# Wide attention: three single-pass products of halves in place of full fp32 products, with the projections moved within a unit

**Profiler page.** How to read it: one execution, slowest core, us unless ns; L and a number is a source line. 1 busy time by engine, 2 the same in 40 slices (tenths; PEclk the granted TensorE clock), 3 DMA queues, 4 the chain that set the end, 5 groups by cost and what they waited for, 6 DMA issues and landing times.

```text
span 1737.3 us, 29999 instructions
## 1 busy us (share of the span) xinstructions
PE 1377.3 (79%) x9690; PEld 1017.3 (59%) x9690; DVE 834.0 (48%) x2160; ACT 701.7 (40%) x1711; POOL 363.8 (21%) x389
## 2 busy tenths in 40 slices
PE   1559859999789999999999759769999379995880
PEld 0449726665466666666666559636666146664770
DVE  5452245663544555555455442255554345536542
ACT  0014315455246666665675314324444125451110
POOL 1335433410100000000000035432310100001646
PEclk9869969999889999999999869989999679995895
DMA  3325534330200000000011025533321133220552
GB/s 119 91 53 168 153 107 114 108 106 13 88 1 4 4 0 3 3 0 3 3 37 28 25 77 159 139 88 96 87 70 35 39 92 84 80 66 25 145 138 69
DMA packets 107529, 118.14 MB, mean 68 GB/s; under 512 B 17445, under 2 KB 85049, under 8 KB 106793
## 3 DMA queue, kind: packets, MB, share of 16 engines
q1 hardware_dynamic: 81176, 92.51, 18.0%
q0 software_dynamic: 7488, 15.35, 4.2%
q10 hardware_dynamic: 18768, 9.05, 1.8%
HBM read 84.08 MB, written 33.46 MB: 68 GB/s over the span
## 4 chain that ended last, share of the span: by engine, by line
PE 47%; DVE 14%; ACT 14%; issue 13%; DMA 4%; POOL 4%; SPq 2%; DVEq 1%; ACTq 0%; POOLq 0%
ACT shared L2401 7%; PE scores L701 7%; PE probs_ps L713 5%; ACT attn_work L2424 4%; PE probs_ps L1526 3%; PE probs_ps L1529 3%; PE mixed L1542 3%; PE scores L1506 3%; PE scores L1508 3%; PE scores L2234 2%; DVE shared L2347 2%; PE misc L2274 2%; POOL w_up L1117 2%; DVE wide_neg_max L2336 2%; PE misc L2220 2%
## 5 line engine op out<-in xcount | busy, mean ns | idle before, releaser
L1747 DVE TENSOR_REDUCE attn_neg_max<-scores 128x4 f32<-128x1024 f32 (+1 forms) x192 | 214.8, 1132 | 180.8 <-PE scores L1508 121.7
L1877 ACT ACTIVATE shared<-probs_ps 128x512 f32<-128x512 f32 (+1 forms) x384 | 195.9, 562 | 146.9 <-PE probs_ps L1529 144.2
L2401 ACT ACTIVATE shared<-scores,wide_neg_max 128x384 f32<-128x384 f32 x256 | 151.8, 593 | 162.2 <-DVE wide_neg_max L2336 125.3
L1529 PE MATMUL probs_ps<-attn_q,attn_k_own 128*128 128x256 f32 (+1 forms) x768 | 193.4, 362 | 0.0
L231 POOL TENSOR_SCALAR ln_var<-ln_mv 128x2 f32<-128x2 f32 (+2 forms) x41 | 9.4, 229 | 822.6 <-DVE ln_mv L223 800.6
L1100 POOL DMA_INDIRECT w_up<-moe_table_x,table_lists x138 | 132.3, 959 | 147.5 <-issue 69.6
L2336 DVE TENSOR_REDUCE wide_neg_max<-scores 128x1 f32<-128x384 f32 x256 | 130.6, 552 | 51.0 <-PE scores L2237 50.2
L1529 PEld LDWEIGHTS probs_ps<-attn_q,attn_k_own 128*128 128x128 f32 x768 | 144.5, 195 | 11.9
L701 PE MATMUL scores<-xnt_stage,w_up 128*128 128x256 f32 x552 | 136.6, 392 | 3.3 <-DVE xnt_stage L916 2.1
L1508 PE MATMUL scores<-attn_k_own,attn_q 128*128 128x512 f32 x256 | 135.5, 597 | 0.0
L1035 ACT ACTIVATE shared<-scores,xnt 128x256 f32<-128x256 f32 x184 | 72.4, 473 | 120.3 <-PE scores L701 120.2
(11 more groups left out here) (274 smaller groups left out, 2338.0 us busy)
## 6 DMA issues: line engine op xcount, KB each, us to landing
w_up<-in_l_up SPq DMA_DIRECT2D x69, 256.0 KB, 2.5
attn_q<-attn_rows_q SPq DMA_DIRECT2D x48, 256.0 KB
attn_rows_k<-attn_work SPq DMA_DIRECT2D x96, 96.0 KB, 1.9
attn_k_own<-attn_rows_k SPq DMA_DIRECT2D x192, 48.0 KB
attn_rows_q<-attn_work SPq DMA_DIRECT2D x96, 96.0 KB, 1.9
moe_table_y<-w_up ACTq DMA_DIRECT2D x69, 128.0 KB
w_down<-in_l_down SPq DMA_DIRECT2D x2, 2048.0 KB, 8.4
attn_work<-in_l_mask SPq DMA_DIRECT2D x8, 512.0 KB, 3.7
```

The costliest lines, as they stand in the source:

```text
L1529: ins = nc.tensor.matmul(heads[:, i, seen], self.m.k_own[:, s, g, 2 * pair + i, kt * P:(kt + 1) * P], self.m.q[:, s, g, seen], start=False ...
L1747: nc.vector.tensor_reduce(self.m.neg_max[:, qt, :, g], scores, AX.X, ALU.max, negate=True).then_inc(self.scores_drained.sem, 1)
L1877: nc.scalar.activation(out, scores, ACT.Exp, scale=float(1 / np.sqrt(HD))).then_inc(self.probs_drained.sem, 1)
L2401: nc.scalar.activation(self.probs[:, p % 2, n, :], k.scores[:, n, 0:S + MEM], ACT.Exp, bias=self.neg_max[:, p % 2, n:n + 1], accum_out=sel ...
```

**Starting point.**

- median of 3 runs: 1745.01 us
- profiled execution, own time: 1739.11 us
- its span in the trace: 1737.3 us
- mean granted TensorE clock: 0.909
- busy share: PE, DVE, ACT, POOL: 79%, 48%, 40%, 21%
- wide attention, about 485 to 925 us; in 503 to 860 us: PE, DVE, ACT busy: 329.2, 195.4, 228.8 us
- granted clock in 503 to 860 us: 1.00
- the chain that ended last, by engine: PE 47%, DVE 14%, ACT 14%, issue 13%

**Task.**

```python
q = (queries @ wq_w + wq_b).reshape(B, S, H, DK).transpose(0, 2, 1, 3)
k_proj = keys @ wk_w + wk_b
v_proj = values @ wv_w + wv_b
k_ext = jnp.concatenate([k_proj, jnp.broadcast_to(mk, (B, MEM, H * DK))], axis=1)
v_ext = jnp.concatenate([v_proj, jnp.broadcast_to(mv, (B, MEM, H * DV))], axis=1)
...
scores = jnp.einsum('bhsd,bhtd->bhst', q, k) / jnp.sqrt(jnp.float32(DK))
attn = jax.nn.softmax(scores, axis=-1)
out = jnp.einsum('bhst,bhtd->bhsd', attn, v)
out = out.transpose(0, 2, 1, 3).reshape(B, S, H * DV)
return out @ wo_w + wo_b
```

**Change tried.** Each fp32 operand of the scores and of the q and k projections is kept as two float32r tiles, a high half (ScalarE writes it, rounded) and a low half (VectorE subtracts the high half from the value). A product is the sum of three float32r matmuls: high by high, high by low, low by high. The halves live in attn_q and attn_k_own, which the narrow attention needs again afterwards, so GpSimd restores attn_k_own's zeros and ones before the next narrow attention, and the DMA queue waits for it. The projection of the next q and k moves from behind the third transpose to behind the first score tile; on ScalarE its eviction moves from behind the fourth exponential to behind the first, and the low halves on VectorE come between the second and the third maximum. The next context is loaded twice, once into a slot of its own, from which its halves are made. The projection of the values and everything behind the scores stays fp32.

```diff
+    def clear_own(self, pool, order):
+
+        nc = self.core.nc
+        order.mark(nc.gpsimd.memset(self.k_own[:].bitcast(F32), 0.0))
+        order.wait()
+        for i in range(GH):
+            ins = nc.gpsimd.memset(self.k_own[i * Q32:i * Q32 + 1, :, :, i, :].bitcast(F32), 1.0)
+            if i < GH - 1:
+                order.mark(ins)
+        order.wait()
+        return ins
+
...
     def gpsimd(self, pool, order):
         k, nc = self.k, self.k.nc
+        if self.own_cleared:
+            self.m.clear_own(pool, order).then_inc(self.own_cleared.sem, 1)
+            pool.wait_ge(*self.own_cleared(1))
+            apart(pool, k)
...
         sp.wait_ge(*self.m.zeroed(1))
+        if self.own_cleared:
+            sp.wait_ge(*self.own_cleared(1))
+            apart(sp, k)
...
         self.mixed_t = work[:, 0:8]
-        self.q, self.key = work[:, 8:10], work[:, 10:12]
+        halves = memory.q[:].rearrange("p s g n -> p (s g) n").rearrange("p (w s h) n -> p w s h n", w=2, s=2)
+        self.q, self.key = halves[:, 0], halves[:, 1]
+        own = memory.k_own[:].rearrange("p s g i n -> p (s g i n)")
+        self.w_halves = own[:, 0:4096].rearrange("p (w h f n) -> p w h f n", w=2, h=2, n=P)
+        self.mem_halves = own[:, 4096:6144].rearrange("p (h f n) -> p h f n", h=2, n=P)
+        self.x_halves, self.ctx_halves = (own[:, at:at + 2 * S].rearrange("p (h n) -> p h n", h=2) for at in (6144, 6144 + 2 * S))
...
-    def xnt(self, b):
-        return self.k.xnt[:, bass.ds(b * S, S)]
+    def t_terms(self, out, first, second):
+
+        nc = self.k.nc
+        nc.tensor.matmul(out, first[0], second[0], start=True, stop=False)
+        nc.tensor.matmul(out, first[0], second[1], start=False, stop=False)
+        return nc.tensor.matmul(out, first[1], second[0], start=False, stop=True)
 
     def t_qk(self, pe, b, p, n):
 
+        k, nc = self.k, self.k.nc
+        pe.wait_ge(*self.misc_drained(n))
+        if p == 0:
+            pe.wait_ge(*self.ctx_lo(b + 1))
+        self.t_terms(k.misc[:, 0:S], [self.w_halves[:, 0, h, p, :] for h in range(2)],
+                     [self.x_halves[:, h, :] for h in range(2)])
+        self.t_terms(k.misc[:, S:2 * S], [self.w_halves[:, 1, h, p, :] for h in range(2)],
+                     [self.ctx_halves[:, h, :] for h in range(2)]).then_inc(self.misc_full.sem, 1)
+
+    def t_v(self, pe, b, p, n):
         k, nc = self.k, self.k.nc
         pe.wait_ge(*self.misc_drained(n))
         if p == 0:
             pe.wait_ge(*self.ctx_loaded(16 * (b + 1)))
-        nc.tensor.matmul(k.misc[:, 0:S], self.wq[:, p, :], self.xnt(b), start=True, stop=True)
-        nc.tensor.matmul(k.misc[:, S:2 * S], self.wk[:, p, :], self.ctx_t, start=True, stop=True)\
-            .then_inc(self.misc_full.sem, 1)
-
-    def t_v(self, pe, p, n):
-        k, nc = self.k, self.k.nc
-        pe.wait_ge(*self.misc_drained(n))
...
-        for j, r in enumerate(heads):
-            nc.tensor.matmul(k.scores[:, 2 * qt + j, 0:S], self.q[r, p % 2, qt * P:(qt + 1) * P],
-                             self.key[r, p % 2, :], start=True, stop=True)
-        for j, r in enumerate(heads):
-            nc.tensor.matmul(k.scores[:, 2 * qt + j, S:S + MEM], self.q[r, p % 2, qt * P:(qt + 1) * P],
-                             self.mem_k[r, p, :], start=True, stop=True).then_inc(self.scores_full.sem, 1)
+        terms = ((0, 0), (0, 1), (1, 0))
+        for n, (a, c) in enumerate(terms):
+            for j, r in enumerate(heads):
+                nc.tensor.matmul(k.scores[:, 2 * qt + j, 0:S], self.q[r, p % 2, a, qt * P:(qt + 1) * P],
+                                 self.key[r, p % 2, c, :], start=(n == 0), stop=(n == 2))
+        for n, (a, c) in enumerate(terms):
+            for j, r in enumerate(heads):
+                ins = nc.tensor.matmul(k.scores[:, 2 * qt + j, S:S + MEM], self.q[r, p % 2, a, qt * P:(qt + 1) * P],
+                                       self.mem_halves[r, c, p, :], start=(n == 0), stop=(n == 2))
+                if n == 2:
+                    ins.then_inc(self.scores_full.sem, 1)
 
...
             self.t_scores(pe, b, p, 0)
+            if not (end and last):
+                self.t_qk(pe, *self.after_unit(b, p), self.use(b, p, "qk"))
             if back:
                 self.t_transpose(pe, *self.before_unit(b, p), 0)
             self.t_scores(pe, b, p, 1)
             if back:
                 for kt in range(1, NK2):
                     self.t_transpose(pe, *self.before_unit(b, p), kt)
-            if not (end and last):
-                self.t_qk(pe, *self.after_unit(b, p), self.use(b, p, "qk"))
             if back:
                 self.t_mix(pe, *self.before_unit(b, p))
             if not (end and last):
-                self.t_v(pe, (p + 1) % self.PAIRS, self.use(b, p, "v"))
-            if p == 5 and not last:
+                self.t_v(pe, *self.after_unit(b, p), self.use(b, p, "v"))
+            if p == 6 and not last:
                 self.t_xnt(pe, b + 1, self.use(b, p, "xnt"))
...
-    def v_max(self, dve, b, p):
+    def v_max(self, dve, b, p, qt):
         k, nc, u = self.k, self.k.nc, self.PAIRS * b + p
-        for n in range(4):
+        for n in (2 * qt, 2 * qt + 1):
             dve.wait_ge(*self.scores_full(4 * u + n + 1))
             nc.vector.tensor_reduce(self.neg_max[:, p % 2, n:n + 1], k.scores[:, n, 0:S + MEM], AX.X, ALU.max,
...
+    def v_qk(self, dve, b, p):
+
+        k, nc = self.k, self.k.nc
+        dve.wait_ge(*self.qk_hi(self.PAIRS * b + p + 1))
+        for out, ps, bias in ((self.q, k.misc[:, 0:S], self.bias[:, 2, p:p + 1]),
+                              (self.key, k.misc[:, S:2 * S], self.bias[:, 1, p:p + 1])):
+            ins = nc.vector.scalar_tensor_tensor(out=out[:, p % 2, 1, :], in0=ps, scalar=bias,
+                                                 in1=out[:, p % 2, 0, :].bitcast(F32), op0=ALU.add, op1=ALU.subtract)
+        ins.then_inc(self.misc_drained.sem, 1)
+
+    def v_xnt(self, dve, b):
+        k, nc = self.k, self.k.nc
+        dve.wait_ge(*self.x_hi(b + 1))
+        nc.vector.tensor_tensor(self.x_halves[:, 1, :], k.misc[:, 0:S], self.x_halves[:, 0, :].bitcast(F32), ALU.subtract)\
+            .then_inc(self.misc_drained.sem, 1)
+
+    def v_ctx(self, dve, b):
+        nc = self.k.nc
+        dve.wait_ge(*self.ctx_hi(b + 1))
+        nc.vector.tensor_tensor(self.ctx_halves[:, 1, :], self.ctx_stage, self.ctx_halves[:, 0, :].bitcast(F32), ALU.subtract)\
+            .then_inc(self.ctx_lo.sem, 1)
+
+    def v_weights(self, dve):
+        nc = self.k.nc
+        for n, (w, out) in enumerate(((self.wq, self.w_halves[:, 0]), (self.wk, self.w_halves[:, 1]),
+                                      (self.mem_k, self.mem_halves))):
+            dve.wait_ge(*self.w_hi(n + 1))
+            nc.vector.scalar_tensor_tensor(out=out[:, 1], in0=w, scalar=1.0 if n else 1.0 / 8, in1=out[:, 0].bitcast(F32),
+                                           op0=ALU.mult, op1=ALU.subtract).then_inc(self.w_lo.sem, 1)
+
...
-            self.v_max(dve, b, p)
+            self.v_max(dve, b, p, 0)
+            if not (end and last):
+                self.v_qk(dve, *self.after_unit(b, p))
+            self.v_max(dve, b, p, 1)
             self.v_normalise(dve, order, b, p)
             if not (end and last):
                 self.v_values(dve, (p + 1) % self.PAIRS, self.use(b, p, "v"))
+            if p == 6 and not last:
+                self.v_xnt(dve, b + 1)
+                self.v_ctx(dve, b + 1)
...
+        self.v_weights(dve)
+        self.v_ctx(dve, 0)
+        self.v_xnt(dve, 0)
+        self.v_qk(dve, 0, 0)
         self.v_values(dve, 0, 2)
...
-        nc.scalar.activation(self.xnt(b), k.misc[:, 0:S], ACT.Copy).then_inc(self.misc_drained.sem, 1)
+        nc.scalar.activation(self.x_halves[:, 0, :], k.misc[:, 0:S], ACT.Copy).then_inc(self.x_hi.sem, 1)
+
+    def s_ctx(self, act, b):
+        act.wait_ge(*self.ctx_staged(16 * (b + 1)))
+        self.k.nc.scalar.activation(self.ctx_halves[:, 0, :], self.ctx_stage, ACT.Copy).then_inc(self.ctx_hi.sem, 1)
+
+    def s_weights(self, act):
+        nc = self.k.nc
+        for n, (w, out) in enumerate(((self.wq, self.w_halves[:, 0]), (self.wk, self.w_halves[:, 1]),
+                                      (self.mem_k, self.mem_halves))):
+            nc.scalar.activation(out[:, 0], w, ACT.Copy, scale=1.0 if n else 1.0 / 8).then_inc(self.w_hi.sem, 1)
 
     def s_qk(self, act, p, n):
 
         k, nc = self.k, self.k.nc
         act.wait_ge(*self.misc_full(n + 1))
-        nc.scalar.activation(self.q[:, p % 2, :], k.misc[:, 0:S], ACT.Identity, scale=1.0 / 8,
-                             bias=self.bias[:, 2, p:p + 1])
-        nc.scalar.activation(self.key[:, p % 2, :], k.misc[:, S:2 * S], ACT.Identity, bias=self.bias[:, 1, p:p + 1])\
-            .then_inc(self.misc_drained.sem, 1)
+        nc.scalar.activation(self.q[:, p % 2, 0, :], k.misc[:, 0:S], ACT.Identity, bias=self.bias[:, 2, p:p + 1])
```

(45 more changed lines are left out.)

**Predicted.** The prediction took a ring through VectorE and ScalarE in the wide attention to bound the kernel. It summed 1745 + 34 for 64 units + 13 for the other terms to 1792, said 1790 us, range 1766 to 1808.

**Effect.** New time over old: 1.0346, so slower.

| | before | after |
|---|---|---|
| median us (lowest to highest) | 1742.39 (1737.26 to 1746.83) | 1803.45 (1797.3 to 1805.72) |
| ratio, 95% interval | | 1.0346 (1.0304 to 1.0388) |
| span of the profiled run | 1737.3 | 1795.1 |

The kernel is 61 us slower. From the page after: the clock in 40 slices, and the costliest group that is new (line, engine, operation, count, then busy us, mean ns, and idle before it).

What follows compares the result with a forecast made beforehand.

Steps and rivals of the forecast that it cites:

- the main term: Wide attention: the longer round was to add some 34 us over 64 units.
- the chain it named: Wide attention: values, maxima, four exponentials with three probability evictions between, normalise, values; 6.40 us without TensorE, 7.33 after.
- a ring through VectorE and ScalarE: Wide attention unit: values, maxima, exponentials, normalise, values close the round although TensorE looks full; 6.40 us without TensorE.
- 0.39 us of free room: Wide attention unit: VectorE waits only 0.39 us for the scores, so without TensorE 6.40 us would remain.
- The ring grows by 0.93 to 7.33 us: Between first and fourth exponential: 3.12 us becomes 4.05 with two evictions and two low halves; unit 0.53 us longer.
- 34 us in 64 units: Wide attention: each of 64 units 0.53 us longer than today, some 34 us in all.
- Splitting x and context at seven batch ends: Making the halves of the next x and context at seven batch ends was to cost 4 us.
- Splitting the weights and the first low halves: Once, between normalised x and first projection: three VectorE passes of 1024 columns plus first low halves, 5 us.
- Clearing the borrowed tile: GpSimd clearing of 6.9 and 7.3 us, mostly beside the experts' last tiles; 4 us delay at the next attention.
- The strongest way to faster: Wide attention: TensorE is the limit, low halves overlap exponentials, unit 5.9 us, about 1700 us; faster by over 0.5%: 0.10.

**Why the prediction was right, and where it was not.**

The kernel went from 1742.39 to 1803.45 us (ratio 1.0346, 1.0304 to 1.0388). The forecast was 1790 us, slower, with 1766 to 1808 as its range. Direction and range held; the main term was too large, another far too small, and the chain it named was one of two.

A unit here is one batch and one pair of heads, from one eviction of the values to the next; a plain one holds no work of a batch's end or of the layer norm. The main cause, shown: the change moves two things within the unit. The projection of the next q and k now stands ahead of TensorE's first transpose and second score tile. It shares one bank with the values, so everything behind it on TensorE waits until VectorE has evicted the values, and ScalarE waits for that TensorE work. And ScalarE's evictions of q and k now stand between the first and the fourth exponential. With these moves alone, in full fp32, the plain unit rose from 6.79 to 7.29 us and the kernel from 1745.82 to 1792.42 us. The three terms are not what lengthens a plain unit: with them it takes 7.12 us.

A second cause comes on top: the granted clock of TensorE, which before was 1.00 from 494 us to the last batch. By the lengths of like units with and without it, the lower clock cost some 17 us of the profiled execution, 13.5 us at six of the seven batch ends and 3.2 us at two output projections.

- *The round is closed by a ring through VectorE and ScalarE, not by TensorE's busy time, and moving work into that ring makes it longer.* Right as a way of reading. The trace before had VectorE starting the maxima 0.81 us after the values' eviction started, and now it is 0.34: the wait for scores, which the forecast counted as 0.39 us of free room and which was 0.47, was used up first.
- *The ring grows by 0.93 to 7.33 us: two evictions, two low halves and a maximum in series.* The unit takes 7.12 us. This step failed in its reason. It left TensorE out. Taking the low halves out of the unit changed nothing (7.12 us), and taking ScalarE's evictions out changed nothing either (7.12 us). Only when the projection also stood behind the second transpose, and the low halves behind the fourth maximum, did the unit fall, to 6.32 us; with the evictions back in that late order it took 7.06 us. So a ring through ScalarE's evictions is real and takes 7.06 us, not 7.33: 6.32 and 0.74 for the evictions. The low halves add nothing to it. In the changed kernel the third exponential starts 0.69 us after the third maximum, where the first starts 0.58 us after its own, so the way through the low halves ends about 0.1 us too early to matter. The longer chain, by 0.06 us, runs through TensorE.
- *34 us in 64 units.* At 0.33 us each the plain part is 21 us. Three units in eight of a batch (output projection, layer norm's statistics, its scaling) rose by 0.39 to 0.42 us more than that, 8.5 us in all, which the forecast didn't have. That the vanished wait of VectorE had hidden such work is argued from the trace; with ScalarE's evictions gone the layer norm's two units were plain ones again.
- *Splitting x and context at seven batch ends: 4 us.* The term that was most mis-sized. The last two units of these seven batches grew by 23.1 us together, 18.5 of them beyond the plain growth. The transposes of x waited for the values' eviction, which they share a bank with; TensorE was idle for 1.33 us instead of 0.62, and in six of seven cases the granted clock then fell from 1.00 to 0.50, from 2.4 to 1.2 GHz, in five of them for some 7 us. Where it stayed at 1.00 the unit took 8.89 us, in those five 11.39 or 11.40. With the transposes in the bank of the mixed values they did not wait, the clock held at every batch end, the unit took 7.8 us and the kernel 1777.88 us, some 25 us less: 21 us of it at the batch ends, 3 us at the output projection. The Trainium skill, TensorE: Matmul & The Clock Gate, section "What's actually happening", says that the clock is set by how busy the engine has been of late. The trace agrees in part: every fall between the batches stood behind a longer wait, but not every such wait was followed by one. The same 1.33 us before the output projection were followed by a fall in two of seven batches.
- *Splitting the weights and the first low halves: 5 us.* 3.6 us, from 8.95 to 12.56 us between the last write of x and the first values. ScalarE's half of the weights and the context was done while the layer before still ran.
- *Clearing the borrowed tile: 4 us.* At most 1.4 us, the growth of everything behind the attention. The clearing took 14.3 us on GpSimd, almost all beside the experts' last tiles.
- *The strongest way to faster: TensorE is the real limit and a unit falls to 5.9 us.* It did not come: the saved passes gave 0.15 us in the projection and nothing in the score tiles (0.84 against 0.85 us). The one kernel that was faster than before, with the late projection and no evictions on ScalarE, leaves out the high halves of all but the first units. It took 1730.75 us, 0.9909 (0.9873 to 0.9945) of the kernel before, and its unit 6.32 us.

That the total came near was in part luck, since errors went opposite ways. By the profiled execution the plain units came out 13 us below their term. The three special units added 8.5 us that the forecast had not, the batch ends came out 14.5 us above theirs, the lower clock at two output projections added 3.2 us and the first two units, in which the clock was at its lower level for longer than before, 3.3 us.

**What to carry to other kernels.**

When work moves earlier on an in-order engine, look at what it waits for, and then at all that stands behind it: the wait is inherited by every later instruction, here by a transpose and a score tile that were ready. Two chains of nearly the same length hide each other, so that taking away either shows nothing; test them together before calling a cost free. And price an added wait of TensorE twice, for its own length and for the clock that may fall behind it: at a batch's end the wait alone cost 1.1 us here (8.89 against 7.8 us), the clock 2.5 us more.

**What the runs showed of the hardware.**

A wait of TensorE of 1.25 to 1.33 us at the end of a batch was followed by the low clock in six of seven batch ends, and in one it was not; without the low halves the same waits were followed by a full clock in three of seven. A wait of the same length before the output projection was followed by the low clock in two of seven batches of the changed kernel, in all seven with ScalarE's evictions left out, and in none with the transposed x in another bank. So in this kernel the length of the wait does not say whether the clock falls; what decides it was not found. Units of one kind therefore come in steps within one execution: 8.9, 9.9 and 11.4 us in the changed kernel. No fall stood directly behind the waits of 0.42 us in every plain unit, or behind those of 0.55 to 0.63 us in the batches of the kernel before.

In this kernel three single-pass products are hardly cheaper than one full fp32 product: six matmuls of 256 columns started 0.12 us apart, 0.82 us in all, for 0.97 us of four fp32 instructions, and with 64 rows, where two heads follow each other, 12 single-pass instructions took 0.84 us and 8 fp32 ones 0.85.
